# Unread TensorE products cut to 256 columns and placed ahead of more steps, in a decoder layer on one core

### Which function is being tuned?

```python
x = layernorm(x + self_attention(x))          # 32 heads of 16, qkv = x @ W(512x1536) + b, no mask
x = layernorm(x + cross_attention(x, ctx))    # 32 query heads, 8 key/value heads of 16, ctx 8x128x128, + mask 128x128
x = layernorm(x + ffn(x))
# ffn, x flattened to 1024 x 512:
routing = softmax(x @ gate_w.T)               # 8 experts
out = (x * (routing @ in_scale)) @ sign(weight).T * (routing @ out_scale) + bias
```

### Which lines change?

The table `UNREAD` names 69 steps in place of 40 and counts 303 units in place of 89. A unit in `unread` is a product of 256 columns in place of 512; in `add_zeros` it is two products of 128 columns in place of four. Of the 303, 272 are for `unread` (before: 80) and 31 for `add_zeros` (before: 9). The order of the steps and all other work stay.

```diff
--- before.py
+++ after.py
@@ -116,16 +116,24 @@
 """)
 
 
-UNREAD = {('A', 0, 'v', 1): 1, ('A', 1, 'q', 0): 1, ('A', 0, 's', 0, 0): 6, ('A', 0, 's', 0, 3): 1,
-          ('A', 0, 's', 1, 2): 2, ('A', 0, 's', 1, 5): 2, ('A', 0, 'st', 0, 0): 2, ('A', 0, 'st', 1, 0): 1,
-          ('B', 0, 's', 0, 3): 1, ('B', 0, 's', 0, 4): 2, ('B', 0, 'xt', 1): 1, ('B', 0, 's', 0, 6): 2,
-          ('B', 0, 'mt', 0): 1, ('A', 1, 's', 0, 4): 1, ('A', 1, 's', 0, 7): 1, ('B', 1, 's', 0, 0): 1,
-          ('A', 1, 'ct', 1): 1, ('B', 1, 'mt', 0): 2, ('B', 1, 'st', 0, 0): 2, ('B', 1, 'st', 0, 2): 2,
-          ('A', 2, 's', 1, 0): 1, ('B', 1, 'pv', 0, 0): 3, ('B', 1, 'ot', 0, 0): 1, ('B', 1, 'is', 1): 1,
-          ('B', 2, 'st', 0, 0): 5, ('B', 2, 'mt', 1): 1, ('B', 2, 'rr', 0): 2, ('B', 3, 'xt', 1): 1,
-          ('B', 3, 's', 0, 0): 7, ('B', 2, 'rt', 1): 1, ('B', 2, 'rr', 1): 1, ('B', 2, 'is', 1): 1,
-          ('B', 3, 'mt', 0): 12, ('B', 3, 'st', 0, 0): 5, ('B', 3, 'pv', 1, 0): 1, ('B', 3, 'rt', 0): 1,
-          ('B', 3, 'cx', 1, 0): 6, ('B', 3, 'rr', 0): 1, ('B', 3, 'rl', 1): 1, ('B', 3, 'rr', 1): 4}
+UNREAD = {('A', 0, 'v', 1): 2, ('A', 1, 'q', 0): 2, ('A', 0, 's', 0, 0): 12, ('A', 0, 's', 0, 2): 4,
+          ('A', 0, 's', 0, 3): 10, ('A', 0, 's', 0, 5): 1, ('A', 0, 's', 0, 6): 1, ('A', 0, 's', 1, 2): 7,
+          ('A', 0, 's', 1, 5): 5, ('A', 0, 'st', 0, 0): 4, ('A', 0, 'st', 0, 1): 1, ('A', 0, 'st', 1, 0): 2,
+          ('A', 0, 'op', 0): 2, ('B', 0, 'xt', 0): 3, ('B', 0, 's', 0, 3): 7, ('B', 0, 's', 0, 4): 4,
+          ('B', 0, 'xt', 1): 2, ('B', 0, 's', 0, 6): 7, ('B', 0, 'mt', 0): 2, ('A', 1, 's', 0, 4): 4,
+          ('A', 1, 's', 0, 6): 1, ('A', 1, 's', 0, 7): 3, ('B', 0, 'st', 0, 3): 3, ('B', 0, 'st', 0, 7): 6,
+          ('B', 0, 'rr', 0): 2, ('B', 1, 's', 0, 0): 2, ('B', 0, 'rt', 1): 6, ('A', 1, 'ct', 1): 2,
+          ('B', 1, 'ctx', 1): 2, ('B', 1, 'mt', 0): 4, ('B', 1, 'st', 0, 0): 4, ('B', 1, 'st', 0, 2): 8,
+          ('A', 2, 's', 1, 0): 4, ('B', 1, 'pv', 0, 0): 6, ('B', 1, 'ot', 0, 0): 4, ('B', 1, 'rr', 0): 1,
+          ('B', 1, 'cx', 1): 7, ('B', 1, 'is', 1): 2, ('A', 3, 's', 0, 0): 3, ('B', 2, 'st', 0, 0): 10,
+          ('A', 3, 's', 0, 6): 3, ('A', 3, 's', 1, 1): 1, ('A', 3, 'mt', 0): 4, ('A', 3, 's', 1, 7): 1,
+          ('B', 2, 'mt', 1): 2, ('B', 2, 'rr', 0): 9, ('B', 2, 'ff', 0): 2, ('B', 3, 'xt', 1): 2,
+          ('B', 3, 's', 0, 0): 14, ('B', 2, 'rt', 1): 2, ('B', 2, 'rr', 1): 2, ('B', 2, 'is', 1): 2,
+          ('B', 3, 's', 1, 0): 3, ('B', 3, 'mt', 0): 24, ('B', 3, 'st', 0, 0): 10, ('B', 3, 'mt', 1): 2,
+          ('B', 3, 'st', 0, 4): 2, ('B', 3, 'ot', 0, 0): 7, ('B', 3, 'st', 1, 4): 6, ('B', 3, 'pv', 1, 0): 2,
+          ('B', 3, 'pv', 1, 1): 6, ('B', 3, 'cx', 0, 0): 7, ('B', 3, 'rt', 0): 2, ('B', 3, 'cx', 1, 0): 12,
+          ('B', 3, 'rr', 0): 2, ('B', 3, 'rl', 1): 2, ('B', 3, 'rt', 1): 1, ('B', 3, 'rr', 1): 8,
+          ('B', 3, 'is', 1, 0): 1}
 
 
 
@@ -1147,14 +1155,14 @@
 
                 held = swT if step[1] == NG - 1 and step[2] not in ("xt", "q") else wH
                 for _ in range(UNREAD.get(step, 0)):
-                    pe.matmul(dst, held[:, 0, 0:P], held[:, 0, 0:H], start=True, stop=True)
+                    pe.matmul(dst[:, 0:HALF], held[:, 0, 0:P], held[:, 0, 0:HALF], start=True, stop=True)
 
             def add_zeros(dst, step):
 
                 if UNREAD.get(step, 0):
                     pe.wait_ge(idents, 3)
-                for _ in range(UNREAD.get(step, 0)):
-                    for r in range(4):
+                for k in range(UNREAD.get(step, 0)):
+                    for r in (2 * (k % 2), 2 * (k % 2) + 1):
                         pe.matmul(dst[0:P // 2, r * P:(r + 1) * P], zeros[:], idb[:], start=False, stop=True, skip_group_check=True)
 
             left = ORDER.index(LEFT)
```

### Where does the old version spend its time?

How to read it: one execution, slowest core, us unless ns; L and a number is a source line. 1 busy time by engine, 2 the same in 40 slices (tenths; PEclk the granted TensorE clock), 3 DMA queues, 4 the chain that set the end, 5 groups by cost and what they waited for, 6 DMA issues and landing times.

```text
span 343.4 us, 7825 instructions
## 1 busy us (share of the span) xinstructions
PE 300.0 (87%) x2731; PEld 223.0 (65%) x2731; DVE 252.6 (74%) x847; ACT 189.8 (55%) x387; POOL 142.5 (41%) x244
## 2 busy tenths in 40 slices
PE   6969979989888999989899999899899987967681
PEld 5949956669564787777558886777467555732361
DVE  1883296245888955879989746899995588798776
ACT  4942820852129768632666687423969927536450
POOL 5499286112227432363373333534361555210411
PEclk9889989999999999999999999999999999899997
DMA  7956683436874010599551125487700034301001
GB/s 266 371 188 194 185 190 100 141 75 187 240 186 123 20 28 3 170 241 258 153 132 37 32 88 162 138 239 160 196 6 16 24 115 105 93 8 61 0 3 61
DMA packets 26456, 42.87 MB, mean 125 GB/s; under 512 B 7517, under 2 KB 18409, under 8 KB 24113
## 3 DMA queue, kind: packets, MB, share of 16 engines
q1 hardware_dynamic: 26105, 41.82, 43.3%
q10 hardware_dynamic: 312, 0.55, 0.4%
HBM read 29.48 MB, written 12.32 MB: 122 GB/s over the span
## 4 chain that ended last, share of the span: by engine, by line
PE 36%; DVE 28%; DMA 9%; ACT 9%; issue 7%; POOL 7%; SPq 2%; DVEq 0%; POOLq 0%; ACTq 0%
PE bank_a L1136 5%; PE bank_a L1138 5%; PE bank_a L1137 5%; DVE masked L1014 4%; DVE nma L931 4%; DMA c_in<-in_ctx_dram 3%; PE bank_a L1247 2%; PE bank_a L1261 2%; PE bank_b L1325 2%; ACT bank_b L782 2%; PE bank_b L1316 2%; DMA ks<-scr_k 2%; PE bank_a L1143 2%; POOL wL L724 2%; DMA qx<-scr_x 1%
## 5 line engine op out<-in xcount | busy, mean ns | idle before, releaser
L1014 DVE CUSTOM_DVE_ANT_0 masked<-bank_b,mraw 128x128 bf16<-128x128 f32 x192 | 42.3, 285 | 1.6 <-PE bank_b L1305 1.6
L791 ACT ACTIVATE pa<-bank_a 128x512 f32<-128x512 f32 x64 | 35.7, 603 | 13.7 <-PE bank_a L1247 12.9
L931 DVE TENSOR_REDUCE nma<-bank_a 128x4 f32<-128x512 f32 x64 | 40.0, 682 | 1.4 <-PE bank_a L1230 1.4
L1136 PE MATMUL bank_a<-xH,wH 128*128 128x256 f32 x128 | 37.0, 289 | 0.2 <-DVE xL L912 0.2
L1138 PE MATMUL bank_a<-xH,wL 128*128 128x256 f32 x128 | 35.7, 279 | 0.0
L1137 PE MATMUL bank_a<-xL,wH 128*128 128x256 f32 x128 | 35.6, 278 | 0.0
L797 ACT ACTIVATE pb<-bank_b 128x512 f32<-128x512 f32 x54 | 30.0, 603 | 6.8 <-PE bank_b L1316 4.4
L922 DVE SCALAR_TENSOR_TENSOR qr<-bank_a,bqk,qkp 128x256 f32<-128x256 f32 x32 | 14.0, 477 | 21.4 <-ACT qkp L762 21.4
L782 ACT ACTIVATE bank_b<-mT 128x512 f32<-128x512 f32 x48 | 27.3, 609 | 2.5 <-DVE x2T L1092 1.8
L656 POOL TENSOR_TENSOR qkp<-qr,qkp 128x512 bf16<-128x512 f32 x16 | 18.5, 1160 | 23.5 <-DVE qkp L927 23.5
L762 ACT ACTIVATE qkp<-bank_a,bqk 128x256 bf16<-128x256 f32 x32 | 13.4, 473 | 21.3 <-PE bank_a L1138 18.9
(11 more groups left out here) (240 smaller groups left out, 789.0 us busy)
## 6 DMA issues: line engine op xcount, KB each, us to landing
scr_q<-qkp SPq DMA_DIRECT2D x8, 384.0 KB, 3.4
qs<-scr_q SPq DMA_DIRECT2D x8, 384.0 KB, 5.0
scr_k<-qkp SPq DMA_DIRECT2D x8, 384.0 KB, 3.2
ks<-scr_k SPq DMA_DIRECT2D x8, 384.0 KB, 4.8
scr_x<-xp SPq DMA_DIRECT2D x8, 384.0 KB, 2.9
qx<-scr_x SPq DMA_DIRECT2D x8, 384.0 KB, 4.2
wraw<-in_L_attn_attn_qkvw_dram SPq DMA_DIRECT2D x2, 1024.0 KB, 8.8
qs<-scr_q SPq DMA_DIRECT2D x8, 256.0 KB, 5.2
```

The lines of the kernel that those rows point to most:

```text
L791: act.activation(pa[:, n % NP, :], pa_bank(i, *step)[:], ACT.Exp, scale=HD ** -0.5).then_inc(*ra.is_empty(i, *step))
L931: dve.tensor_reduce(nma[:, b, 4 * j:4 * j + 4], pa_bank(i, *step)[:].rearrange("p (m t) -> p m t", m=KT), AX.X, ALU.max, negate=True).then ...
L1014: last = dve.tensor_tensor_reduce(masked[:, part * P:(part + 1) * P], pb_bank(i, *step)[:, r * P:(r + 1) * P], mraw[:], -1.0, -LOWEST, ALU ...
L1136: pe.matmul(dst, lh, rh, start=kt == 0, stop=False)
```

### How long did it take before?

| | |
|---|---|
| median of 3 runs | 347.68 us (346.65 to 350.04) |
| the profiled execution's own time | 345.2 us |
| its span | 343.4 us |
| mean granted TensorE clock | 0.975 |
| DMA | 42.87 MB, 125 GB/s over the span |
| share of the chain that ended last | PE 36%, DVE 28%, DMA 9%, ACT 9%, issue 7%, POOL 7% |

### What happened to the run time?

New time over old: 1.0085, so slower.

The changed kernel took 351.89 us (median of 9 runs, 349.45 to 353.1) against 348.26 us (9 runs, 346.65 to 350.83) for the kernel before: ratio 1.0085, 95% interval [1.0051, 1.012]. It is slower, by about 3.0 us. (Ratios here leave disturbed executions out; medians include them.) Its profiled execution took 349.56 us, that of the kernel before 345.2 us, so the two traces lie 4.1 us apart in span, a little more than the kernels do.

The account below looks back on a forecast made before the run. The kernel was taken to wait in turn on four engines, none alone setting the end. Added work mostly free, 2.5 us gained by the clock less 2.5 us of delay: no change, 347.5 us, range 343.5 to 352.5.

Parts of the forecast that it names:

- The added work: Whole kernel: about 112 more halves and 26 small products, 15 us more TensorE work against 43 us of idle time.
- The tail: Last stage: 6 and 7 products (0.72 and 0.84 us) fit waits of 0.77 to 0.98 us, issued before the wait.
- the delay: Where fill comes behind a wait for a free bank: 1.5 to 3 us, entered in the sum as 2.5 us.
- two more filled banks: Before the A scores: ten products, 1.2 us, against two reductions of 0.68 us; VectorE may starve for some tenths.
- the return by the clock: Half-speed stretches at 49.6 to 53.2 and 292 to 295.3 us: about 1.7 us each, 3.4 together, 2.5 in the sum.
- The strongest other way: Fills behind bank waits and in the last 40 us: 0.2 us at some thirty places, 353 us; over 1% slower 0.30.

Follow-up runs that it names:

- only the additions of the middle: Kernel before with fill in halves, plus only the 69 units the change adds between about 66 and 291 us: 354.79 us, ratio 1.0185.
- only the tail's additions: Kernel before with fill in halves, plus only the 37 units the change adds from about 281 us to the end: 349.49 us, ratio 1.0023.
- the halving alone: Kernel before with every fill product of 512 columns as two of 256, no columns added: 351.07 us, ratio 1.0033.
- the head's: Kernel before with fill in halves, plus only the 19 units the change adds before 66 us: 350.29 us, ratio 1.0065.

### Why was the prediction wrong?

**The outcome and its cause.** Forecast was no change, 347.5 us, as the sum of 2.5 us of delay and 2.5 us won by the clock; measured was 0.85% slower, 348.26 to 351.89 us. The main cause is unread work that stands behind a wait for its bank instead of ahead of it, above all at nine steps in the middle of the kernel (`B0.s:0,3`, `B0.s:0,6`, `B0.st:0,3`, `B0.st:0,7`, `B0.rt:1`, `B1.st:0,2`, `A2.s:1,0`, `B1.ot:0,0`, `B2.rr:0`). The same instructions lose 3.2 us there between the two traces (0.9, 0.65, 0.95 and 0.7 us in four stretches), and some 4.1 us with the smaller places named below; the clock returned about 1.5 us. With only the additions of the middle the loss was larger than the change's, ratio 1.0185 [1.0144, 1.0226], and the same stretches lost 3.05 us; with the nine steps put back and all other additions kept they lost 0.01 us; with six of the products moved ahead of their wait, onto a free bank, the 0.65 us of that place were gone.

**The added work: right.** 15 us were counted; TensorE's busy time rose by 13.9 us, and its idle time shrank by about ten.

**The tail: right.** Fill of 0.72 and 0.84 us was set against waits of 0.77 to 0.98 us and called free. Between 287 and 331 us the changed kernel lost 0.02 us. It works because those steps write a bank that nobody else uses any more, so that their fill is issued before the wait.

**The step that failed first: the delay, "I estimate 1.5 to 3 us from all such places", 2.5 us in the sum; it was about 4.1.** The prediction named waits for a bank only before the scores of thread A, where two more filled banks were to keep VectorE at work. But the steps `s`, `st`, `ot`, `rt` and `rr` of thread B wait for a bank as well: for VectorE or ScalarE to empty it, or for ScalarE to lay the mask in it. With such a wait the step is late by its whole fill (0.72 us for six products before `B0.rt:1`). Nine steps, one of them a score of thread A, made 3.2 us. Another 0.3 us near 242 us (`A3.s:0,6`), 0.5 us between 54.7 and 60.5 us (`A0.s:1,2`, `A0.s:1,5`, `A0.st:0,1`) and 0.1 us near 70 us (`A0.op:0`) were lost in the changed kernel and with the nine put back; with only the tail's additions the last two stretches lost nothing. So before the scores of thread A two more filled banks did not keep the loss off either: VectorE's idle time ahead of its reduction there rose from 1.4 to 3.0 us. Not every such place keeps its loss: two products behind a wait for ScalarE before `B1.ctx:1` made that step 0.34 us late, and 0.7 us further on nothing of it was left, as TensorE had another wait there. And 7 new products before `B1.cx:1`, which waits for its operand, cost nothing: the gap was 1.24 us before and 1.17 after. So a count that fits the length of a wait is not enough; it matters what the wait is for, and whether TensorE waits again soon. The Trainium skill, page "PSUM — Partial Sum Buffer", section "PSUM bank collisions raise a hardware error", says that two engines on one bank and quadrant at a time are an error and are not arbitrated: by that the fill cannot be moved ahead on its own bank. No run here shows it, and the run that moved the fill took another bank.

**The second step that failed: the return by the clock, 2.5 us in the sum; it was about 1.5.** Forecast were two half-speed stretches lifted, 1.7 us each, 3.4 together, of which 2.5 entered the sum without a reason. In the trace one went (near 50 us), and matched instructions won back 1.3 us across it; the other, near 292 us, stayed. "The new fills lie ahead of both" did not hold there: the change adds no product between 281 and 297 us of the kernel before, and TensorE was busy 1.10 and 1.20 of 2 us in the two windows ahead of the slow stretch, as it had been with 1.11 and 1.19. Over its nine runs the mean granted clock was 0.978 in the changed kernel, and 0.969 over the later runs of the kernel before; by the slope over 23 of those (1.7 us for 0.01) that is some 1.5 us returned, an estimate. The stretch near 50 us ran at full clock in all four traces that have the additions ahead of it, and in one of the four that do not (the tail's additions alone): that speaks for the fill and does not show it. The Trainium skill, page "TensorE: Matmul & The Clock Gate", section "What's actually happening", has it that "activity releases the throttle"; the mean clock of the full change fits that; the kernel with the middle's additions alone, at 0.955 under the 0.968 of the halving alone, does not. Which of the fills raises the clock stays open.

**What stays open.** 4.1 us lost less 1.5 returned is 2.6, and 3.0 were measured. The kernels with halved products and none of the costly nine additions also stood above the kernel before: 1.0033 [0.9992, 1.0074] with the halving alone, 1.0023 [0.9992, 1.0054] with the tail's additions, 1.0065 [1.0013, 1.0117] with the head's, 1.0045 [1.0006, 1.0084] with the nine put back. At the fills the halving costs nothing (gaps equal to 0.02 us, but for one that was shorter). Yet the runs behind its ratio took 349.43 us on average against 347.83, at 0.968 and 0.969 of the clock, so the mean clock does not account for that either. Whether halving costs some 0.3% elsewhere was not settled.

**The strongest other way** named in the prediction, many small delays adding up (0.2 us at some thirty places, with no return by the clock, 353 us), comes nearest to what happened. But the delays came in fewer and larger pieces, none of them in the last 40 us, and the mean clock rose.

### What carries over to other kernels?

Before filler work is put into an engine's idle time, ask of each wait what is waited for and where the filler writes. Filler that needs the awaited resource starts when the wait ends and was paid in full here wherever the engine then ran without idle time; filler on a resource of its own, issued ahead of the wait, was free here up to the length of the wait. When the order of instructions is kept, subtract the start times of the same instruction in the two traces: the loss shows as steps, each at the instruction that caused it, and another kernel without the cause tells a step from scatter.

### What did the runs show that I had not expected?

- Executions of one kernel differ through the clock: the kernel before took 346.40 us at a mean granted clock of 0.981 and 350.15 us at 0.961. The half-speed stretches moved between executions: the tail's additions alone had none near 309 us, the halving alone had one there, and the kernel with the six products moved had one there too, though its tail was filled.
- The same DMA lands at different times. From the start of the load of `qx` to its landing near 149 us the chain of waits has 4.71 us in the kernel before, 5.39 with the halving alone, 5.46 and 5.47 with the head's and the tail's additions alone, and 4.92 in the changed kernel. For the load of `ks` near 45 us TensorE waited 0.15 us in the kernel before, 0.90 in the changed one and 3.79 with the halving alone, with as many columns of fill ahead of it. A single pair of traces has steps of 0.7 us that no edit made.
- Products of 256 columns with a weight load each followed each other at 0.12 us, and two of them took no longer than one of 512.
